# Cross attention plus a shared-key causal part on one core: the gate's columns beside k, a reordered VectorE list, other banks

## What was changed

The gate's 16 columns move into the weight tile of q, k and v, between k and v, and are multiplied together with k into bank A; v is multiplied separately into the second half of q's bank C. The key is turned between the two products. The columns of k and v are ordered (d h) instead of (h d). Comparison and selection are fused into one operation on k and one on v; the gate is applied to the values instead of the outputs; epsilon is added on GpSimd. VectorE's list is reordered, the statistics of a batch are taken one step earlier, the maxima alternate between two banks from batch 1 on, and the last cross batch's outputs are turned in other banks. The ramp's places move accordingly.

```diff
         def bank_max_f(b, n):
-            return BANK_D if b.c >= 2 and n % 2 else 0
+            return BANK_D if b.c >= 1 and n % 2 else 0
+        def bank_outputs(b):
+            return BANK_PV if b.c == B - 1 else BANK_D
+        def bank_back(b):
+            return BANK_B if b.c == B - 1 else BANK_D
...
+        K_COL, G_COL, V_COL = C, 2 * C, 2 * C + H
...
# GpSimd
-            def inverse_std(r, ready, signal, b):
+            def inverse_std(r, mv, ready, signal, b):
                 pool.wait_ge(ready, b.times(1, 1))
-                nc.gpsimd.tensor_tensor(r[:, 1:2], r[:, 0:1], half_power[:, :], ALU.pow).then_inc(signal, 1)
+                chain(nc.gpsimd.tensor_scalar(r, mv[:, 1:2], EPS, None, ALU.add))
+                nc.gpsimd.tensor_tensor(r, r, half_power[:, :], ALU.pow).then_inc(signal, 1)
...
# TensorE
-            def f_project_kv(b):
-                reached(pe, S["f_selected"], b, 1)
+            def f_project_kg(b):
+                reached(pe, S["f_k_selected"], b, 1)
+                pe.wait_ge(S["f_xnT"], b.times(1, 1))
                 for c in range(PT):
-                    last = mm(psum[:, BANK_A, :], xnT[:, c, :], wfT[:, c, C:3 * C], start=(c == 0), stop=(c == PT - 1))
-                last.then_inc(S["f_kv_mm"], 1)
+                    last = mm(psum[:, BANK_A, 0:C + H], xnT[:, c, :], wfT[:, c, K_COL:K_COL + C + H],
+                              start=(c == 0), stop=(c == PT - 1))
+                last.then_inc(S["f_kg_mm"], 1)
+            def f_project_v(b):
+                pe.wait_ge(S["f_q_copied"], b.times(1, 1))
+                for c in range(PT):
+                    last = mm(psum[:, BANK_C, C:2 * C], xnT[:, c, :], wfT[:, c, V_COL:V_COL + C],
+                              start=(c == 0), stop=(c == PT - 1))
+                last.then_inc(S["f_v_mm"], 1)
-            def f_project_gq(b):
+            def f_project_q(b):
                 pe.wait_ge(S["f_xnT"], b.times(1, 1))
+                reached(pe, S["f_v_selected"], b, 1)
...
-                for c in range(PT):
-                    mm(psum[:, BANK_C, PT * T:PT * T + H], xnT[:, c, :], wgT[:, c, :], start=(c == 0), stop=(c == PT - 1))
...
+                    if n == 0 and s.c == 0:
+                        turn_outputs(Batch(B - 1))
...
             def f_after_units(s):
                 if live(new):
-                    f_project_gq(new)
+                    f_project_q(new)
...
                 if live(new):
-                    f_project_kv(new)
+                    f_project_kg(new)
                 if live(nxt2):
                     f_turn_k(nxt2)
+                if live(new):
+                    f_project_v(new)
...
# ScalarE, causal_step
                 for n in range(4):
-                    if n == 2 and live(new):
+                    if n == 3 and live(new):
                         f_copy_x(new)
...
                 if live(new):
                     f_mid_q(new)
+                    f_copy_logit(new)
                 if live(nxt2):
                     f_copy_k(nxt2)
...
# VectorE
+                def choose(self, n, columns, signal):
+                    chain.passed(self.head)
+                    v.scalar_tensor_tensor(kv_sel[:, n], rank[:, :].unsqueeze(1).to_broadcast([P, DF, H]),
+                                           rank_top[:, 0:1], columns.rearrange("p (d h) -> p d h", h=H),
+                                           ALU.is_ge, ALU.mult).then_inc(signal, 1)
+                def choose_key(self):
+                    nxt2 = self.nxt2
+                    if live(nxt2):
+                        dve.wait_ge(S["f_kg_mm"], nxt2.times(1, 1))
+                        self.choose(0, psum[:, BANK_A, 0:C], S["f_k_selected"])
+                    if live(self.before):
+                        self.recip = finish(0, self.before)
+                    if live(nxt2):
+                        dve.wait_ge(S["f_k_selected"], nxt2.times(1, 1))
+                        kv = chain.mark(v.tensor_reduce(out=kv_one[:, 0, :], in_=kv_sel[:, 0], op=ALU.add, axis=AX.X))
+                        for part in range(3):
+                            kv = lay_out_k(part, kv)
+                        lay_out_k(3, kv)
...
+                def enter(self):
+                    self.rank_heads()        # top logit, fused compare and rank, top rank
+                    self.normalise_new()
+                def first_maxima(self):
                     self.reduce_max(0)
-                    self.head = self.choose_part(2, self.head)
...
+                    self.choose_value()
                 def maxima(self):
                     self.reduce_max(1)
-                    self.head = self.choose_part(3, self.head)
+                    self.sum_values()
                     self.reduce_max(2)
                     self.reduce_max(3)
...
                 def values(self):
+                    self.choose_key()
+                    self.moments_next()
+                    self.weigh_values()
+                    if live(self.before):
+                        finish(1, self.before, self.recip)
```

More of the change, by code:

```diff
@@ L727, in cross_step @@
                             value_product(b, q, j // 2)
+                    if place(s, h) == (-2, 3):
+                        f_project_v(Batch(0))
                     if h == 3 and live(s):
@@ L742, in cross_step @@
                         turn_mask()
-                    if h == 1 and live(out_b):
+                    if h == 1 and live(out_b) and out_b.c < B - 1:
                         if ffn_weights_due(s + -1) is not None:
-                            pe.wait_ge(S["wf_copied"], PT + ffn_weights_due(s + -1))
+                            pe.wait_ge(S["wf_copied"], min(PT * (ffn_weights_due(s + -1) + 1), 3 * PT + 1))
                         turn_outputs(out_b)
@@ L942, in copy_ffn_weights @@
                     elif part < 3:
-                        copy(wfT[:, :, part * C:(part + 1) * C],
-                             psum[:, BANK_D, :].rearrange("p (c o) -> p c o", c=PT)).then_inc(S["wf_copied"], 1)
+                        first = K_COL if part == 1 else V_COL
+                        for c in range(PT):
+                            copy(wfT[:, c, first:first + C].rearrange("p (d h) -> p h d", h=H),
+                                 psum[:, BANK_D, c * C:(c + 1) * C].rearrange("p (h d) -> p h d", h=H))\
+                                .then_inc(S["wf_copied"], 1)
                     else:
-                        copy(wgT[:, :, :], psum[:, BANK_D, 0:PT * H].rearrange("p (c h) -> p c h", c=PT))\
+                        copy(wfT[:, :, G_COL:G_COL + H], psum[:, BANK_D, 0:PT * H].rearrange("p (c h) -> p c h", c=PT))\
                             .then_inc(S["wf_copied"], 1)
@@ L1050, in f_copy_q, with f_copy_logit @@
             def f_copy_q(b):
-                act.wait_ge(S["f_gq_mm"], b.times(1, 1))
+                act.wait_ge(S["f_q_mm"], b.times(1, 1))
                 reached(act, S["f_q_low"], b, 1)
-                copy(logit[:, :], psum[:, BANK_C, PT * T:PT * T + H])
                 copy(qf_f[:, :], psum[:, BANK_C, 0:PT * T]).then_inc(S["f_q_copied"], 1)
+            def f_copy_logit(b):
+                act.wait_ge(S["f_kg_mm"], b.times(1, 1))
+                copy(neg_logit[:, :], psum[:, BANK_A, C:C + H], scale=-1.0).then_inc(S["f_logit_in"], 1)
             def f_high_q(b):
@@ L1211, in cross_step @@
                     at = place(s, h)
[L1212 to L1215, removed]
+                    if at == (-4, 12):
+                        ramp[-4].moments_next()
+                    if at == (-3, 2):
+                        ramp[-3].normalise_new()
+                    if at == (-3, 7):
+                        ramp[-3].moments_next()
                     if at == (-2, 1):
-                        ramp[-2].enter()
-                    if at == (-2, 2):
-                        ramp[-2].norm()
+                        ramp[-2].normalise_new()
                     if at == (-2, 4):
+                        ramp[-2].rank_heads()
+                        ramp[-2].first_maxima()
+                    if at == (-2, 6):
                         ramp[-2].maxima()
-                    if at == (-2, 6):
+                    if at == (-2, 7):
                         ramp[-2].values()
@@ L1226, in cross_step @@
                     if at == (-1, 2):
-                        ramp[-1].norm()
+                        ramp[-1].first_maxima()
                     if at == (-1, 6):
@@ L1233, in cross_step @@
                         ramp[0].enter()
-                    if at == (0, 4):
-                        ramp[0].norm()
+                    if at == (0, 2):
+                        ramp[0].first_maxima()
                     if at == (0, 6):
@@ L1239, in cross_step @@
                         ramp[0].values()
-                    if h in (12, 13, 14) and s.c > -4:
+                    if h in (12, 13) and s.c > -4:
                         for b in moments_due(s):
@@ L1314, in finish @@
```

(57 more changed lines are left out.)

187 lines of the change are left out of this document (77 added, 110 removed).

## The computation

```python
# x: 16 batches of 128 tokens x 256; ctx: 16 x 16-head input; H = 16 heads
x = x + tanh(g_xattn) * cross_attention(layernorm(x), ctx, mask)     # the cross part

def _L0_ffn_ref(x, W_gate, W_qkv):                                    # the causal part
    gating = softmax(x @ W_gate.T)                  # per token, over 16 heads
    idx = argmax(gating); indicator = one_hot(idx, H)
    top1_val = max(gating)
    q, k, v = split(x @ W_qkv.T, 3)
    k_shared = einsum('bth,bthd->btd', indicator, k)             # one head's k per token
    v_shared = einsum('bth,bthd->btd', indicator * top1_val, v)  # and its v, weighted
    att = softmax(causal(einsum('bhqd,bkd->bhqk', q, k_shared) / sqrt(hd)))
    return einsum('bhqk,bkd->bhqd', att, v_shared)

x = x + tanh(g_ffn) * _L0_ffn_ref(layernorm(x), W_gate, W_qkv)
```

## Baseline

| | before |
|---|---|
| median of 3 runs (lowest, highest) | 423.61 us (420.51, 424.57) |
| profiled execution: time, span | 421.22 us, 419.5 us |
| TensorE matmul busy | 368.6 us, 88% |
| VectorE busy | 343.9 us, 82% |
| ScalarE busy | 269.2 us, 64% |
| GpSimd busy | 167.6 us, 40% |
| chain that ended last: TensorE | 62% |

### Profiler output for the unedited kernel

How to read it: one execution, slowest core, us unless ns; L and a number is a source line. 1 busy time by engine, 2 the same in 40 slices (tenths; PEclk the granted TensorE clock), 3 DMA queues, 4 the chain that set the end, 5 groups by cost and what they waited for, 6 DMA issues and landing times.

```text
span 419.5 us, 9272 instructions
## 1 busy us (share of the span) xinstructions
PE 368.6 (88%) x3206; PEld 165.5 (39%) x3206; DVE 343.9 (82%) x881; ACT 269.2 (64%) x620; POOL 167.6 (40%) x298
## 2 busy tenths in 40 slices
PE   3628849999999999999999899988999999999954
PEld 2313313333333434333333344334555455545421
DVE  4568846999999999999999985357999999999952
ACT  2322136888888888888887776644665566655542
POOL 1875321434323432434310010113666666566533
PEclk9999999999999999999999999999999999999995
DMA  4497795876666658686365001201342233223220
GB/s 128 122 190 155 148 198 146 184 175 163 153 147 144 170 126 176 124 184 149 92 125 126 4 20 39 58 20 41 85 110 72 73 102 106 73 74 101 74 61 25
DMA packets 61173, 46.82 MB, mean 112 GB/s; under 512 B 19174, under 2 KB 56504, under 8 KB 61128
## 3 DMA queue, kind: packets, MB, share of 16 engines
q1 hardware_dynamic: 59876, 45.65, 46.6%
q10 hardware_dynamic: 1252, 0.59, 0.5%
HBM read 27.84 MB, written 17.92 MB: 109 GB/s over the span
## 4 chain that ended last, share of the span: by engine, by line
PE 62%; issue 7%; DVE 7%; ACT 7%; DMA 6%; SPq 4%; POOL 4%; ACTq 0%; POOLq 0%; DVEq 0%
PE psum L664 12%; PE psum L621 12%; PE psum L800 7%; PE psum L834 4%; PE psum L812 4%; DMA pairs<-qk_levels 3%; PE psum L838 3%; ACT probs L971 3%; PE psum L860 2%; PE psum L649 2%; DVE neg_max L1207 2%; PE psum L681 2%; PE psum L853 2%; POOL qk_f L513 2%; POOL qk_rest L519 2%
## 5 line engine op out<-in xcount | busy, mean ns | idle before, releaser
L1207 DVE TENSOR_REDUCE neg_max<-psum 128x2 f32<-128x512 f32 x256 | 167.6, 683 | 23.1 <-PE psum L621 22.6
L971 ACT ACTIVATE probs<-psum 128x512 f32<-128x512 f32 x256 | 148.9, 599 | 44.7 <-PE psum L649 42.4
L621 PE MATMUL psum<-stacks 54*128 54x256 bf16 x512 | 101.8, 292 | 19.4 <-DMA stacks<-aug_pairs 6.1
L649 PE MATMUL psum<-stacks 56*128 56x256 bf16 x512 | 99.5, 280 | 0.3
L664 PE MATMUL psum<-probs,v_cols 128*32 128x256 f32 x1024 | 83.1, 396 | 1.1 <-ACT pv_out L908 0.5
L621 PEld LDWEIGHTS psum<-stacks 54*128 54x128 bf16 x512 | 30.3, 96 | 99.1 <-issue 50.7
L1338 DVE TENSOR_REDUCE neg_max_f<-psum 128x4 f32<-128x512 f32 x64 | 43.6, 688 | 18.6 <-PE psum L838 18.4
L544 POOL TENSOR_SCALAR_AFFINE_SELECT probs_f<-probs_f 128x512 f32<-128x512 f32 x64 | 40.8, 651 | 24.8 <-ACT probs_f L1095 22.0
L513 POOL TENSOR_TENSOR qk_f<-qk_raw,mask_all 128x512 f32<-128x512 f32 x16 | 20.3, 1272 | 70.6 <-ACT qk_raw L908 70.6
L1095 ACT ACTIVATE probs_f<-psum 128x512 f32<-128x512 f32 x64 | 36.4, 595 | 4.7 <-PE psum L853 3.8
L519 POOL TENSOR_TENSOR qk_rest<-qk_f,qk_levels 128x512 f32<-128x512 f32 x16 | 18.8, 1178 | 36.2 <-ACT qk_levels L908 36.2
(11 more groups left out here) (127 smaller groups left out, 564.6 us busy)
## 6 DMA issues: line engine op xcount, KB each, us to landing
stacks<-pairs SPq DMA_DIRECT2D x32, 384.0 KB
pairs<-qk_levels SPq DMA_DIRECT2D x31, 192.0 KB, 2.2
pairs<-qk_levels SPq DMA_DIRECT2D x31, 128.0 KB, 2.2
qf_levels<-qf_lev SPq DMA_DIRECT2D x32, 96.0 KB, 1.9
qf_stack<-qf_levels SPq DMA_DIRECT2D x16, 192.0 KB, 2.8
xs<-in_x SPq DMA_DIRECT2D x16, 128.0 KB, 4.2
ctx<-in_ctx SPq DMA_DIRECT2D x16, 128.0 KB, 2.2
mask_all<-in_mask_Bx1x_fk SPq DMA_DIRECT2D x16, 128.0 KB, 4.0
```

Of the source, the lines that this page charges most:

```text
L621: last = mm(psum[:, bank_max[b.times(H, h) % len(bank_max)], t * C:(t + 1) * C], stacks[first:first + MAX_X, b.slot(RING), 0, h // 2, t * ...
L649: last = mm(psum[:, bank_exp[h % 2], t * C:(t + 1) * C], stacks[first:first + ROWS_X, b.slot(RING), 1, h // 2, t * P:(t + 1) * P], stacks[ ...
L971: nc.scalar.activation(probs[:, quad % 2, j, :], psum[:, bank_exp[e % 2], :], ACT.Exp)\
L1207: v.tensor_reduce(out=neg_max[:, nxt.slot(), h % 2, h // 2 * PT:(h // 2 + 1) * PT], in_=psum[:, bank_max[nxt.times(H, h) % len(bank_max)], ...
```

## Forecast, written ahead of the run

The prediction took TensorE's ordered list, waiting once per step for VectorE at the key, to bound the kernel. Some 12 steps at 0.6 us (7 us) plus about 1 us in the ramp gave 415.5 us, range 408 to 422 us.

## Measured

Change in run time: -3.0%.

The kernel after takes 409.87 us (median of 4 runs, 409.02 to 410.45); the kernel before took 422.16 us beside it. The ratio is 0.9699, with a 95% interval of 0.9662 to 0.9736: 3.0% faster, 12.3 us. The profiled executions, 421.22 us and 409.38 us, have spans of 419.5 us and 407.6 us, 11.9 us apart.

A forecast was written before the change was run, and what follows sets the result against it.

The forecast's parts named there:

- TensorE's ordered list is the chain: Steady causal step of 8.31 us: TensorE, busy 8.16 us, sets the time, waiting for VectorE only at the key.
- Gate product, 0.41 us per step off the chain: TensorE, steady step: removing the gate product saves 0.41 us; sixteen more columns beside k give back about 0.1 us.
- Key turned before v's product, 0.29 us per step: Steady step: turning the key earlier runs ScalarE's key copy under the v product, hiding its 0.29 us.
- VectorE falls to about 7.7 us: VectorE, steady step: after removed operations, splits and exposed latency it needs about 7.7 us, like TensorE alone.
- the 0.5 and 0.1 us that were forecast: VectorE, steady step: four small operations go, some 0.13 us each; split sum and selection give at most 0.1 us.
- the latency that the key's chain exposes: VectorE, steady step: the key's chain, now less interleaved, exposes about 0.4 us of latency.
- 0.6 us over 12 full steps, 7 us: Steady causal stage: each of some 12 full steps gains 0.6 us, 7 us together.
- Ramp, 1 us: Ramp, VectorE busy 8.16 of 14 us: freed banks and earlier statistics give about 1 us.
- The strongest way to the other side: VectorE's loop exceeds 8.31 us by 0.2 us, reordered ramp loses 2 us: 428 us; chance of slower 0.08.

## Afterwards

### Why the prediction was right, and where its steps were not

The kernel became 12.3 us faster, from 422.16 to 409.87 us, where 8 us were forecast. The main cause is that VectorE's list is put in order of need and TensorE's is shortened together, so that the key's hand-over no longer leaves VectorE idle: a causal step fell from 8.31 to 7.96 us. With VectorE's old order alone put back, the kernel took 414.98 us and the step 8.23 us; with the gate product alone put back on TensorE, 414.24 us and 8.22 us. Either one cancels three quarters of the step's gain; the two totals hold, besides, differences of the start and of TensorE's clock at the end, which are told below. The second cause is the banks in the ramp, the stretch between the first maxima of batch 0 and batch 2: with the old banks and the old place of the last outputs put back the kernel took 413.32 us at an unchanged step.

That the time came out inside the range was partly luck: the steps gained half of what was forecast for them, and the ramp and two stretches that were hardly in the sum made up for it.

**"TensorE's ordered list is the chain": this step failed.** With the gate product left out of the kernel before, the step grew to 8.74 us and the kernel to 426.27 us against 421.75 us. The step before was a loop: from the first maximum through VectorE's list to the key, 6.97 us, and from the key over TensorE and ScalarE to the next first maximum, 1.34 us, with 0.44 us of it idle on VectorE. That TensorE was busy for 8.16 of 8.31 us, and named by the chain view, hid that. The two loops were of nearly equal length, and the view can only follow one.

**Gate product, 0.41 us per step off the chain: right only in company.** Alone it was worth nothing; put back into the kernel after it cost 0.26 us per step (4.4 us in all, of which not everything is the steps').

**Key turned before v's product, 0.29 us per step: worth nothing in a full step.** With the key turned behind v's product the steps stayed at 7.95 us, since VectorE had other work in that time. It was worth 0.76 us once, between batches 13 and 14, where that work is gone.

**VectorE falls to about 7.7 us: mis-sized by 0.25 us.** VectorE's list took 7.87 us before (8.31 us less 0.44 us of waiting) and takes 7.95 us after, with no wait for data. It did not get shorter; what the step gained is the wait. The four operations that went stood in it for 0.14, 0.14, 0.15 and 0.06 us, overlaps left out, and selection and sum fell from 1.49 to 1.39 us: the 0.5 and 0.1 us that were forecast. So the term that was too small is the latency that the key's chain exposes: 0.4 us forecast, about 0.7 us by difference (an estimate: 7.87 - 0.5 - 0.1 + 0.7 = 7.97 us). The operations of the key's layout, which before had others between them, now run one behind the other. GpSimd is not the reason: it lengthens two of VectorE's operations in either step, by 0.69 us before and by 0.66 us after. The whole order matters all the same: in the kernel before without the gate product and with the key's layout moved ahead, VectorE waited for nothing, but its old operations took 8.51 us, four of them lengthened.

**0.6 us over 12 full steps, 7 us: too large.** The twelve steps from batch 2 to batch 14 gained 3.5 us. One of them took 8.65 us, with a VectorE operation lengthened to 0.74 us from 0.23 us under GpSimd's.

**Ramp, 1 us: too small.** Between the first maxima of batches 0 and 2 the traces differ by 3.7 us, of which 2.5 us came back with the old banks. With one bank a maximum and the filling of its bank took 1.4 us, with two banks 0.6 us.

**Ahead of batch 0's first maximum** the traces differ by 3.6 us, of which the sum had at most what earlier statistics were to give within the ramp's 1 us. Of these, 2.0 us were there at 234 us, ahead of nearly all causal work, and between 65 and 70 us alone the distance grew by 1.9 us. There TensorE's matmuls for the cross part's scores change from 0.42 to 0.27 us, at about 64 us in the kernel after and at 69 us in the kernel before (start us, us, instruction; the kernel before, then the kernel after):

```profile
66.54 0.42 PE L621 MATMUL psum<-stacks 54*128 54x256 bf16 x1
```

```profile
66.27 0.27 PE L628 MATMUL psum<-stacks 54*128 54x256 bf16 x1
```

This step to 0.27 us came between 64 and 69 us in all eight traces, with old and with new lists, so this part does not look like the change's; the granted clock of these windows is given as 1.00 on both sides, and the reason stays open. The other 1.5 us hang on the lists. In the kernel before TensorE stands idle for 1.17 us ahead of turning batch 0's normalised rows,

```profile
241.01 0.41 PE L793 MATMUL psum<-ident,xn_f 128*128 128x128 f32 x2 [1.17 <-issue]
```

and so it does in all three traces with the old lists. In none of the five with the new lists, where the statistics come a step earlier, does it.

**Behind batch 12** the kernel after gained 2.0 us, also not in the sum; 1.7 us of it lie in the three steps up to batch 15 (22.7 us instead of 24.4 us). The two steps up to batch 14 took 16.62 us before and 15.62 us after, 16.45 us with VectorE's order put back and 16.19 us with the gate product put back. What these two runs lost further on (42.1 and 41.7 us for the whole stretch, against 39.6 us) is for the most part a spell of TensorE at a granted clock of 0.50, about 1.5 us each, that neither the trace before nor the one after has there. In the run with VectorE's old order it stands in this window (after its length: busy us of TensorE, weight loads, VectorE, ScalarE and GpSimd, each with its count, granted clock, DMA share, GB/s):

```profile
395.00:397.00 2.00, 2.00 (x12) 1.18 (x11) 0.69 (x1) 1.17 (x2) 0.64 (x1) 0.50 0.01 4
```

**The strongest way to the other side**, a VectorE loop longer than 8.31 us, did happen, but in another kernel: in the one before without the gate product (8.74 us).

### What to carry to other kernels

Where two engines hand a small result round a loop, measure the loop: from the start of the consumer's list to the producer's result, plus the hand-over. An engine that is 98% busy need not be what sets the period, and taking work off it may bring nothing, here 0.43 us more per step, until the other list is reordered so that what feeds the hand-over comes first and everything else fills it. When reductions alternate with an engine that fills their bank, a second bank is worth about the time of a filling, here up to 0.8 us per maximum (1.4 us against 0.6 us).

### What the runs showed of the hardware

Some VectorE operations are lengthened while a GpSimd operation is under way, and their records show busy time, not waiting. In the kernel before, the last subtraction of the key and GpSimd's operation under which it lies end at 334.97 and 334.94 us. GpSimd's and VectorE's timeline (start us, us, instruction):

```profile
334.27 0.67 POOL L558 TENSOR_TENSOR qf_lev<-qf_rest,qf_lev 128x256 bf16<-128x256 f32 x1 [0.82 <-ACT qf_lev L908]
```

```profile
334.43 0.54 DVE L1307 TENSOR_TENSOR kf_rows<-kf_rest,kf_rows 128x16 bf16<-128x16 f32 x1
```

In the kernel after the same subtraction takes 0.17 us, and the earlier one, which there falls under GpSimd, 0.58 us. The remainder of the maxima is the reverse: it lies under GpSimd's masks in the kernel before and not in the kernel after (VectorE's timelines, before and after):

```profile
323.02 0.49 DVE L1147 TENSOR_TENSOR maxf_levels<-neg_max_f,maxf_levels 128x16 bf16<-128x16 f32 x1
```

```profile
315.07 0.17 DVE L1189 TENSOR_TENSOR maxf_levels<-neg_max_f,maxf_levels 128x16 bf16<-128x16 f32 x1
```

The normalisation takes 0.41 us before and 0.68 us after, under GpSimd's levels of q. The maxima, which are reductions out of PSUM, kept their 0.68 us under GpSimd's masks. Taking TensorE's gate product away from the kernel before moved GpSimd's operations 0.24 us forward against VectorE's, and the step grew by 0.43 us. That the one made the other is read from overlaps in the traces; no run moved GpSimd's work by itself.

The Trainium skill's page "SBUF — State Buffer", section "Who interferes with whom", says that a VectorE instruction with two SBUF inputs contends with a GpSimd instruction that reads SBUF, that one in a two-port mode does too, the later of the two waiting for the whole of the other, and that a reduction is free of this. The traces agree: 0.58 us against 0.19 us for the key's remainder (two SBUF inputs), which ends within 0.05 us of GpSimd's operation, and 0.68 us throughout for the maxima.
